# Reordering the set-up of an eight-core adaLN + sparse-FFN kernel: where the modulation rows are kept, and when their products and the first loads are issued

### Which function is being tuned?

```python
mod = (silu(c) @ wmod).reshape(16, 6, 1, 1024)       # wmod: 1024 x 6144
sa, ca, ga, sb, cb, gb = (mod[:, i] for i in range(6))
ga = (2*(ga >= 0) - 1) * maximum(abs(ga), 0.25)      # gb alike
h = layernorm(x) * (1 + ca) + sa                     # x: 16 x 2048 x 1024
x = x + ga * attn(h)
h = layernorm(x) * (1 + cb) + sb
x = x + gb * ffn(h)

def attn(h):
    D = fractal_dimension(h)          # a scalar, from the first 1024 values of h
    x1 = ifft(fft(h) * wave_filter(D, 1024)).real
    bits = sigmoid(x1 @ W_el + b_el) > 0.5
    return x1 + golay_correct(bits) @ W_le + b_le

def ffn(h):                           # W1: 4096 x 1024, W2: 1024 x 4096
    r = clip(layernorm(h) @ router_W.T + router_b, -10, 10)
    phi, idx = top_k(softplus(r), 8)
    Z = phi / (sum(phi) + 1e-6) * tanh(sum(phi))
    dyn = ((h . unit(U)[idx]) * Z) @ unit(V)[idx] * gamma
    return gelu(h @ W1.T) @ W2.T + dyn
```

### What was edited?

- The rows lie in `wgc`, `ut` and `vg` (the buffers of the router's W, U and V) instead of `w1t`. So W1's last two groups are loaded right behind the others, and RWT, UT and V wait until the rows in their buffer have been used and stored.
- x of tile 0 is loaded after four units instead of at once; its norm comes after the filter on VectorE, its transposes between units 13 and 14 on TensorE. The loads of W1 are released at 8, 11, 14, 17 and 20 units instead of 4, 8, 12, 16 and 20.
- TensorE does units 11 to 19 between the steps of the filter's chain and ahead of the tables. Units 16 to 19 stood behind the tables, between the steps of tile 0's attention part. Unit 20 now stands between the two `pe_conv`, units 21 to 23 behind them.
- The gate of gb is worked out inside `v_h2` of tile 0, and gb is spread after the fourth W1 piece of tile 0.

```diff
     wm_st = [w2f[:, 0:2048], w2f[:, 2048:4096], xsf[:, 2048:4096], xsf[:, 4096:6144]]
-    w1f = w1t.ap().bitcast(F32).rearrange("p a b c -> p a (b c)")
-    modr = [w1f[0:4, p // 2 % 2, E * (p % 2):E * (p % 2 + 1)] for p in range(6)]
+    rowf = [b.ap().bitcast(F32).rearrange("p a b -> p (a b)") for b in (wgc, ut, vg)]
+    modr = [rowf[p // 2][0:4, E * (p % 2):E * (p % 2 + 1)] for p in range(6)]
...
         "cst_d c_d ht_d wle_d wel_d x00_d silu wm_d0 wm_d1 wm_d2 wm_d3 wm_used "
-        "lnb_d rb_d row_sa row_ca row_ga row_cb row_sb row_gb gate_ga gate_gb rows_d "
+        "lnb_d rb_d row_sa row_ca row_ga row_cb row_sb row_gb gate_ga gate_gb rows_d rows_e "
...
             wmod_load(sp, i)
-        row_store(sp, 0, 2, "gate_ga")
-        row_store(sp, 2, 3, "row_cb")
-        row_store(sp, 1, 4, "row_sb")
-        row_store(sp, 3, 5, "gate_gb")
+        row_store(sp, 0, 2, "gate_ga", "rows_d")
+        row_store(sp, 2, 3, "row_cb", "rows_d")
+        row_store(sp, 1, 4, "row_sb", "rows_e")
+        row_store(sp, 3, 5, "gate_gb", "rows_e")
...
                 if w == 1 and t == TPB - 2:
-                    sp.wait_ge(S["rows_d"], 64)
+                    sp.wait_ge(S["rows_d"], 32)
+                    sp.wait_ge(S["rows_e"], 32)
...
 
-    def row_store(sp, kind, piece, ready):
+    def row_store(sp, kind, piece, ready, done):
         sp.wait_ge(S[ready], 1)
-        sp.dma_start(out=AP(bcs_h, kind * 4 * E, [[E, 4], [1, E]]), in_=modr[piece]).then_inc(S["rows_d"], 16)
+        sp.dma_start(out=AP(bcs_h, kind * 4 * E, [[E, 4], [1, E]]), in_=modr[piece]).then_inc(S[done], 16)
...
     def gpsimd_program(pool):
+        pool.dma_start(out=welf, in_=welh.rearrange("p c j -> p (c j)")).then_inc(S["wel_d"], 16)
+        pool.dma_start(out=wlef, in_=wleh[:]).then_inc(S["wle_d"], 16)
+        pool.wait_ge(S["wm_used"], 4)
...
         pool.dma_start(out=ht_sb[:], in_=hth[:]).then_inc(S["ht_d"], 16)
-        pool.dma_start(out=welf, in_=welh.rearrange("p c j -> p (c j)")).then_inc(S["wel_d"], 16)
-        pool.dma_start(out=wlef, in_=wleh[:]).then_inc(S["wle_d"], 16)
...
         for q in range(4):
-            pool.wait_ge(S["wm_used"], 4 * q + 4)
+            pool.wait_ge(S["wm_used"], 3 * q + 8)
...
         pool.wait_ge(S["wm_used"], 20)
-        w1_load(pool, 4)
-        w1_load(pool, 5)
+        for q in range(4, 8):
+            w1_load(pool, q)
...
             w2_cast_load(pool, l)
+        pool.wait_ge(S["sacol_mm"], 1)
+        pool.wait_ge(S["dvec_c"], 1)
         pool.dma_start(out=wgc.ap().rearrange("p c j -> p (c j)"), in_=rwh[:]).then_inc(S["rw_d"], 16)
+        pool.wait_ge(S["rows_d"], 32)
+        pool.wait_ge(S["bc_mm"], 2)
         pool.dma_start(out=ut.ap().rearrange("p c j -> p (c j)"), in_=uh[:]).then_inc(S["ut_d"], 16)
+        pool.wait_ge(S["rows_e"], 32)
+        pool.wait_ge(S["bc_mm"], 4)
         pool.dma_start(out=vg.ap().rearrange("p k d -> p (k d)"), in_=vh[:]).then_inc(S["v_d"], 16)
-        pool.wait_ge(S["gate_gb"], 1)
         pool.dma_start(out=gambc, in_=AP(gamh, 0, [[0, 128], [1, E]])).then_inc(S["gam_d"], 16)
-        pool.wait_ge(S["rows_d"], 64)
-        pool.wait_ge(S["bc_mm"], 4)
-        w1_load(pool, 6)
-        w1_load(pool, 7)
...
     def pe_first(pe):
-        for p in range(8):
+        for p in range(4):
+            pe_w1(pe, 0, p)
+        pe.wait_ge(S["gate_gb"], 1)
+        pe.wait_ge(S["bcsb_c"], 2)
+        pe_bcast(pe, 5, 4)
+        for p in range(4, 8):
...
         pe.wait_ge(S["silu"], 1)
-        pe_wmod(pe, 0)
+        for i in range(8):
+            pe_unit(pe, i)
         pe.wait_ge(S["cst_d"], 112)
-        pe_h1(pe, 0)
-        pe_wmod(pe, 1)
-        pe.wait_ge(S["h1_c"], 2)
...
         mm.then_inc(S["sacol_mm"], 1)
-        pe_wmod(pe, 2)
+        for i in range(8, 11):
+            pe_unit(pe, i)
...
         pe.matmul(psap[0:32, 1, 0:4], onef[0:1, 0:32], d0[0:1, 36:40], start=True, stop=True).then_inc(S["dbc_mm"], 1)
+        pe_unit(pe, 11)
...
         pe.matmul(psap[0:32, 3, 32:64], tabs[:, 160:192], dft[:, 96:128], start=False, stop=True).then_inc(S["w_mm"], 1)
-        pe_wmod(pe, 3)
+        pe_unit(pe, 12)
+        pe_unit(pe, 13)
+        pe.wait_ge(S["sacol_c"], 1)
+        pe_h1(pe, 0)
+        for i in range(14, 20):
+            pe_unit(pe, i)
...
         pe_bcast(pe, 2, 2)
-        pe_unit(pe, 16)
         pe_lat(pe, 0)
-        pe_unit(pe, 17)
-        pe_syn(pe, 0)
-        pe_ws(pe, 0)
-        pe_unit(pe, 18)
-        pe_conv(pe, 0, 0)
-        pe_unit(pe, 19)
-        pe_conv(pe, 0, 1)
...
         pe_bcast(pe, 3, 2)
+        pe_syn(pe, 0)
...
         pe_bcast(pe, 4, 4)
-        pe_wmod(pe, 5)
+        pe_ws(pe, 0)
+        pe_conv(pe, 0, 0)
+        pe_unit(pe, 20)
+        pe_conv(pe, 0, 1)
+        for i in range(21, 24):
+            pe_unit(pe, i)
         pe_h2(pe, 0)
-        pe.wait_ge(S["gate_gb"], 1)
-        pe_bcast(pe, 5, 4)
...
         pe.wait_ge(S["wels_c"], 1)
-        pe.wait_ge(S["sacol_c"], 1)
+        pe.wait_ge(S["h1_c"], 2)
...
 
-    def pe_wmod(pe, piece):
-        if piece in (2, 4):
-            pe.wait_ge(S["row_sa" if piece == 2 else "row_ga"], 1)
-        if piece in (3, 5):
-            pe.wait_ge(S["row_ca" if piece == 3 else "row_cb"], 1)
-        for u in range(4):
-            pe_unit(pe, 4 * piece + u)
-
...
         piece, u = i // 4, i % 4
-        if i == 16:
-            pe.wait_ge(S["row_ga"], 1)
+        if u == 0 and piece >= 2:
+            pe.wait_ge(S[("row_sa", "row_ca", "row_ga", "row_cb")[piece - 2]], 1)
...
             v.drain()
+        if n == 0:
+            v_gate(v, 5, "row_gb", "gate_gb")
...
         v.drain().then_inc(S["cst_c"], 1)
-        v_norm1(v, 0)
...
         v_filter(v)
+        v_norm1(v, 0)
...
         v_h2(v, 0)
-        v_gate(v, 5, "row_gb", "gate_gb")
...
     def a_first(act):
-        for p in range(8):
+        for p in range(4):
+            a_gelu(act, 0, p)
+        a_bcast(act, 4, 4, 1, "bcgb_c")
+        for p in range(4, 8):
...
         table(act, 6)
-        a_h1(act, 0)
+        act.wait_ge(S["cst_c"], 1)
...
         table(act, 9)
-        a_row(act, 2, "row_ga", False)
...
         act.activation(dft[:, 256:288], dft[:, 160:192], AF.Sin).then_inc(S["sin_a"], 1)
+        a_row(act, 2, "row_ga", False)
...
         table(act, 10)
+        a_h1(act, 0)
...
         a_row(act, 3, "row_cb", True)
+        a_row(act, 4, "row_sb", False)
...
         a_bcast(act, 1, 2, 0, "bcga_c")
-        a_qcopy(act, 0, 0)
-        a_row(act, 4, "row_sb", False)
-        a_qcopy(act, 0, 1)
...
         a_bcast(act, 3, 4, 3, "bcsb_c")
+        a_qcopy(act, 0, 0)
+        a_qcopy(act, 0, 1)
...
         a_h2(act, 0)
-        a_bcast(act, 4, 4, 1, "bcgb_c")
```

### What does the profiler show before the change?

The page is one execution under the profiler, slowest core; times in us unless marked ns, Lnnn a source line. Parts: engine busy times, 40 slices in busy tenths (PEclk is TensorE's granted clock), DMA queues, the critical chain, the costliest instruction groups (busy, mean ns, idle before and its releaser), DMA issues.

```text
span 1398.8 us, 21660 instructions; the slowest of 8 cores (1370.2 to 1398.8 us)
## 1 busy us (share of the span) xinstructions
PE 1306.3 (93%) x7773; PEld 747.1 (53%) x7773; DVE 762.5 (55%) x1747; ACT 311.0 (22%) x463; POOL 51.7 (4%) x100
## 2 busy tenths in 40 slices
PE   6759886789999999999979999999999999999997
PEld 1112443356565656565646665665656565656574
DVE  3323524776666665666555757565655665665421
ACT  1101241221212122222203121212121222213220
POOL 1000200000000000000000000000000000000000
PEclk9978898989999999999989999999999999999999
DMA  8995899635646463756466465656465757573544
GB/s 280 264 230 153 160 197 220 160 124 130 193 114 210 121 203 129 211 129 211 128 150 175 146 187 130 203 127 187 126 204 125 209 128 211 129 208 102 166 135 144
DMA packets 131067, 236.39 MB, mean 169 GB/s; under 512 B 82467, under 2 KB 82775, under 8 KB 126482
## 3 DMA queue, kind: packets, MB, share of 16 engines
q1 hardware_dynamic: 116528, 180.20, 45.0%
q0 software_dynamic: 13536, 54.21, 16.6%
q10 hardware_dynamic: 898, 0.59, 0.2%
HBM read 211.05 MB, written 25.24 MB: 169 GB/s over the span
## 4 chain that ended last, share of the span: by engine, by line
PE 79%; DMA 12%; DVE 4%; DVEq 1%; issue 1%; SPq 1%; ACT 1%; POOL 0%; ACTq 0%; POOLq 0%
PE ps L634 29%; PE ps L654 29%; DMA w2r<-W2T 4%; PE ps L527 4%; PE ps L669 3%; PE ps L615 3%; PE ps L612 3%; DMA xs<-wmod 3%; PE ps L587 2%; PE ps L584 2%; DMA w2r<-w2bf_scr 2%; DMA w2bf_scr<-w2r 1%; DMA h2k<-ext_scr 1%; PE ps L559 1%; DMA ext_scr<-zt 1%
## 5 line engine op out<-in xcount | busy, mean ns | idle before, releaser
L654 PE MATMUL ps<-w2r,hid 128*128 128x512 bf16 x2048 | 460.4, 383 | 28.7 <-DMA w2r<-W2T 18.0
L634 PE MATMUL ps<-h2t,w1t 128*128 128x256 bf16 x4096 | 465.1, 274 | 0.2 <-ACT hid L1212 0.2
L634 PEld LDWEIGHTS ps<-h2t,w1t 128*128 128x128 bf16 x4096 | 398.1, 98 | 63.2 <-issue 8.5
L654 PEld LDWEIGHTS ps<-w2r,hid 128*128 128x128 bf16 x2048 | 200.1, 99 | 273.8 <-issue 45.5
L1212 ACT ACTIVATE hid<-ps 128x512 bf16<-128x512 f32 x256 | 152.7, 597 | 406.0 <-PE ps L634 405.5
L794 DVE TENSOR_TENSOR tmp<-ps,qsb 128x512 f32<-128x512 f32 x32 | 22.1, 692 | 167.0 <-ACT qsb L1188 166.9
L768 DVE TENSOR_SCALAR h1t<-h1t,sacol 128x256 bf16<-128x256 bf16 x128 | 34.3, 343 | 127.3 <-DMA h1t<-xnb 127.3
L741 DVE BATCH_NORM_STATS2 st<-xs 128x6 f32<-128x512 f32 x128 | 79.1, 681 | 22.8 <-DMA xs<-x 18.4
L868 DVE TENSOR_TENSOR tmp<-ps,bcg 128x512 f32<-128x512 f32 x64 | 41.2, 686 | 55.7 <-PE ps L669 53.0
L1194 ACT ACTIVATE hls<-ps 128x512 f32<-128x512 f32 x32 | 19.1, 597 | 222.4 <-PE ps L615 222.4
L612 PE MATMUL ps<-wgc,h2t 128*128 128x512 bf16 x256 | 62.0, 386 | 1.5 <-ACT h2t L1094 1.5
(11 more groups left out here) (197 smaller groups left out, 884.8 us busy)
## 6 DMA issues: line engine op xcount, KB each, us to landing
w2r<-w2bf_scr SPq DMA_DIRECT2D x240, 512.0 KB, 4.5
xs<-x POOLq DMA_DIRECT2D x32, 512.0 KB, 7.2
out<-xs POOLq DMA_DIRECT2D x32, 512.0 KB, 3.0
w2r<-wmod SPq DMA_DIRECT2D x12, 1024.0 KB, 12.0
xs<-wmod SPq DMA_DIRECT2D x12, 1024.0 KB, 15.4
w1t<-W1T POOLq DMA_DIRECT2D x8, 1024.0 KB, 16.1
w2r<-W2T POOLq DMA_DIRECT2D x16, 512.0 KB, 12.8
w2bf_scr<-w2r SPq DMA_DIRECT2D x16, 512.0 KB, 8.8
```

The lines of the kernel that those rows point to most:

```text
L634: mm = pe.matmul(psap[:, 2 + p % 2, T * j:T * (j + 1)], w1t[:, grp, c, o:o + 128], h2t[:, t % 2, c, :], start=(c == 0), stop=(c == 7))
L654: mm = pe.matmul(bout[g][h], hid[:, w % 2, 2 * i + j, 128 * g:128 * (g + 1)], w2r[:, k % 4, j, 512 * h:512 * (h + 1)], start=(w == 0 and i ...
```

### How fast was the old version?

| | before |
|---|---|
| time, median of 3 | 1402.09 us (1400.32 to 1403.78) |
| the profiled execution's own time | 1399.81 us |
| span of its slowest core (core 2) | 1398.8 us |
| spans of the eight cores | 1370.2 to 1398.8 us |
| TensorE busy (PE) | 1306.3 us, 93% |
| VectorE / ScalarE busy | 762.5 us, 55% / 311.0 us, 22% |
| mean DMA rate, all of the span | 169 GB/s |

### What was expected?

Two limits alternate in the set-up, with DMA nearly full for most of it; TensorE limits from the second tile. Gains not added, bounded by the 19 us gap plus some: about 20 us less, 15.8 from units; 1382 us, range 1366 to 1397.

### What happened to the run time?

New time over old: 0.9925, so faster.

| | before | after |
|---|---|---|
| time, median | 1402.24 us (4 runs, 1400.32 to 1403.78) | 1391.69 us (4 runs, 1390.72 to 1392.15) |
| ratio to before, 95% interval | | 0.9925 [0.9907, 0.9942] |
| profiled execution's own time | 1399.81 us | 1391.86 us |
| span of its slowest core | 1398.8 us (core 2) | 1390.8 us (core 2) |

The account below looks back on a forecast made before the run.

Parts of the forecast that it names:

- The other term: Set-up, 100 to 130 us: 19 us of unused transfer time, into which W1's last two groups go; bounds the gain.
- the term of 15.8 us: Set-up: units 16 to 19, moved ahead of the tables, take 15.8 us off the path to the 24th unit.
- a gain at the 24th unit: W2's loads start about 15.8 us earlier; from the second tile on, TensorE limits and keeps an earlier start.
- The way to a slower time: Set-up: bounce lands some 20 us later, V's wait for gb's broadcast holds back W2; about 1408 us, chance 0.06.

### Why was the prediction right in direction and range, and too large in its size?

The forecast was 1382 us, a gain of 20 us, of which 15.8 us were to come from moving four units of the modulation product ahead of the tables; measured were 1391.7 us, a gain of 10.6 us (ratio 0.9925, interval 0.9907 to 0.9942). The other term, which was not added to it, was the idle time of the transfers, 19 us, into which W1's last two groups were to go. The direction was right because that term was real; that the time fell into the range although the term of 15.8 us did not come is luck.

**The main cause of the gain is where the six modulation rows lie.** In the kernel before they lay in W1's room, so W1's last two groups (4 MB of reads) were issued only at 164 us, between the loads of W2, one of which then waited 31.5 us until its buffer had been stored:

```profile
225.70 0.53 POOL L347 DMA_DIRECT2D w2r<-W2T  x1 [31.48 <-DMA w2bf_scr<-w2r]
```

With the rows in the buffers of the router's W, U and V, these groups go out with the two before them, at 109 us in the changed kernel. Putting these two loads back cost 7.2 us; the new home alone, with the order of the engines' work left as before, gave 7.9 us; the whole change gave 10.8 us (all three on kernels whose later transposing DMAs, behind the set-up, are plain copies, and with an interval of some 4 to 5 us each). The rest of the change, with only these two loads where they were before, gave 3.6 us, which is not clear of noise.

Both parts act through one quantity: the time in which the DMA engines stand idle before TensorE can multiply by the second of W2's four quarters in tile 0. From the packets in the traces, mean of the eight cores, one execution each (kernels with plain copies):

| | DMA share, 100 to 130 us | 130 to 160 us | idle up to the second quarter, us | second quarter starts, us | TensorE starts on tile 1, us |
|---|---|---|---|---|---|
| before | 0.46 | 0.70 | 28.8 | 214.7 | 294.1 |
| new home of the rows alone | 0.46 | 0.99 | 20.1 | 208.1 | 287.2 |
| the change, with W1's last two loads put back | 0.87 | 0.60 | 19.4 | 207.5 | 286.2 |
| the whole change | 0.98 | 0.77 | 11.6 | 199.4 | 282.0 |
| the same, with all of W1 held back until the 20th unit | 1.02 | 1.03 | 6.0 | 194.5 | 273.1 |

(Recorded packets overlap a little, so that a full share can read 1.03.) In each row the second quarter comes 186 to 189 us after the start, plus the idle time: the same bytes have to arrive. So the forecast was right that the bytes stay the same and that the idle time bounds the gain; of its two terms this one carried, and it stood second. But W1's last two groups do not fill the gap that the forecast had for them, from 100 to 130 us. The new home alone leaves the shares from 100 to 130 us as they were and fills the stretch from 130 to 160; the earlier stretch is filled by the new order of work, with which the blocks of wmod no longer wait behind steps of tile 0 and the 20th unit releases loads of W1 at 108 us. Up to the second quarter the two parts are worth about the same in these traces, 6.6 and 7.2 us, though no unit was done earlier with the new home alone; in the time only the new home is clear of noise.

**The step that failed is the term of 15.8 us for units 16 to 19**, the four that were moved ahead of the tables. It took the time in which TensorE waited for the filter's bounce through HBM as free for units. A unit needs its 1 MB block of wmod, and the blocks were not there: TensorE's timeline after (start, duration, instruction, idle before and its releaser) shows the last units ahead of the tables waiting for them.

```profile
86.41 3.59 PE L528 MATMUL ps<-w2r,sil 128*4 128x512 f32 x8 [0.80 <-DMA w2r<-wmod]
97.58 6.24 PE L528 MATMUL ps<-xs,sil 128*4 128x512 f32 x8 [7.58 <-DMA xs<-wmod]
104.78 3.59 PE L528 MATMUL ps<-xs,sil 128*4 128x512 f32 x8 [0.96 <-DMA xs<-wmod]
108.31 0.56 PE L499 MATMUL ps<-zk,h2k 128*128 128x24 bf16 x16
```

TensorE does its work in the order written, so the tables stand behind unit 19 and begin at 108.3 us. Before, what they waited for was the bounce itself, and they began at 100.5 us:

```profile
100.48 0.58 PE L490 MATMUL ps<-zk,h2k 128*128 128x24 bf16 x16 [14.54 <-DMA h2k<-ext_scr]
```

The bounce was late as well. Its two loads (median from issue to landing, before and after) shared the transfers with more of wmod and W1,

```profile
h2k<-ext_scr ACTq DMA_DIRECT2D x2, 224.0 KB, 15.1
```

```profile
h2k<-ext_scr ACTq DMA_DIRECT2D x2, 224.0 KB, 23.8
```

and the last landed at 104.4 us instead of 100.3, although both were issued 5 us earlier: with no unit ahead of them the tables would still have been 4 us late. From the tables' start to the end of the 24th unit it is 37.9 us instead of 49.5, so 11.6 us are saved behind that start and 7.8 lost ahead of it: the 24th unit gained 3.7 us on this core and 2.1 us on the mean of the cores. The 11.6 are not 15.8 because the pieces left behind the tables ran slower. In the 10 us from 120 to 130 the granted clock was 0.50, the lower of its two levels (1.2 GHz), where it had been 1.00 in the kernel before; TensorE had waited 7.6 and 1.0 us for the last two blocks ahead of the tables, then 0.2 and 0.7 us for VectorE. Four matmuls of the convolution took 1.86 us there and 0.97 us in the next group, at 133 us.

**The term can be had, and it is then worth less than its size.** W1 takes the transfers that wmod needs. With all of W1 held back until the 20th unit (in the changed kernel the first half goes out from the 8th unit on), TensorE of core 2 waited 9.7 us for wmod in the first 110 us instead of 25.9, the tables began 20.2 us and the 24th unit was done 19.3 us earlier on the mean of the cores, but the time fell by 8.7 us only, give or take some 6. W2's loads follow the 24th unit, and the same bytes of W1 stand ahead of them: 4.9 of the 19.3 us were left at the second quarter of W2. The forecast was therefore wrong in a second way, when it let a gain at the 24th unit run on to the end undiminished. The Trainium skill says of this sharing, in DMA: Bandwidth & Descriptors, under Queues, rings and completion order, that each DMA engine takes turns between the queues that have work for it. The traces agree in that holding back W1, which GpSimd issues, brought wmod, which SyncE issues, sooner, by 20 us over 20 blocks; the turns themselves they do not show.

**Part of the gain was given back in the middle.** On the profiled core tile 1 started 13.0 us earlier, and 8.0 us were left at the end. The loss is in the two steps in which the rows of the second sequence are loaded and spread over the partitions, in the same queue as W2's loads. TensorE's wait for W2 there (in all, times, longest) was, before and after,

```profile
PE ps L654 <- DMA w2r<-w2bf_scr: 9.3, 1, 9.3
```

```profile
PE ps L655 <- DMA w2r<-w2bf_scr: 11.8, 1, 11.8
```

and on the mean of the cores the two steps cost 9.6 us above an undisturbed step before and 15.5 us after. Without these loads both steps were 72.8 us and the kernel 14.4 us faster, give or take some 7. That they are the cause of the long steps is shown; why they cost more in the changed kernel is not. It goes with how far apart the cores' times at tile 2 lie, each counted from the core's own first instruction: 26 us before and 8 us after. Over all kernels the two steps cost 8.3 to 9.6 us where these times lay 15 to 26 us apart, and 10.8 to 15.5 us where 3 to 8 us apart. No trace shows when the cores started against each other, and no run set them apart on purpose, so that the loads of several cores meet is a guess. The closer ends have a good side, since the time is that of the slowest core: on the mean of the eight cores the kernels before and after with plain copies lie 6.6 us apart (1390.5 and 1383.9 us), in time 10.8.

**The way to a slower time did not come about.** It had the bounce through HBM land some 20 us later, and V's load, which waits for gb's broadcast, hold back W2 behind it in the queue. The bounce landed 4 us later and was not what the tables waited for after the change, and V did not hold up W2: V's load went out at 165.5 us, and the loads of W2 behind it waited from 174 us on for TensorE and for stores.

What stays open: the remaining 3 us of the gain, which belong to the order of the engines' work (gb's broadcast behind the first W1 pieces, x of tile 0 behind sa and ca, the units) if they are more than noise, were not split further; an interval of some 4 us is wider than any of them.

### What carries over to other kernels?

In a set-up that streams weights, ask of each move two things: whether the data of the moved work is already there, and which transfers stand ahead of the next thing that is needed; an idle engine is no free time if it would wait for a load. A buffer that is lent to scratch data delays the load that belongs in it, so lend the one whose own load is needed last. A bulk load that is released early takes from the transfers that the critical chain waits for: holding the first 8 MB of W1 back until the 20th unit, where the other 8 MB were released already, was worth another 8.7 us, give or take some 6. And where the same bytes have to arrive in any order, add up the idle time of the transfers before they are needed: here the start of W2's second quarter, less that idle time, was the same within 3 us in all five kernels compared.

### What did the runs show of the hardware that was not expected?

Four loads that spread a row of 4 KB over 128 partitions (512 KB each) cost the changed kernel 14.4 us (give or take some 7) by holding back the weight loads behind them in the same queue. Over the runs they cost TensorE 8.3 to 9.6 us where the cores' times lay 15 to 26 us apart, and 15.5, 10.8 and 15.1 us where they lay 8, 6 and 3 us apart.

At a full DMA share the profile gives 301 GB/s from 100 to 110 us after, and 188 GB/s from 120 to 130 us, when loads of W1 that are cast to bf16 took most of the packets' time. A cast load is counted there by the bytes that it writes. The profile has 1024 KB for each of W1's eight groups,

```profile
w1t<-W1T POOLq DMA_DIRECT2D x8, 1024.0 KB, 18.1
```

and each is 128 x 4096 numbers of float32 in HBM, 2 MB that have to be read. Counted by what is read, the same 10 us come to some 330 GB/s (an estimate from the packets: 1.46 MB written by casting loads, taken twice, and 0.41 MB of others), so the lower figure is not a slower transfer.
